# Attention probabilities turned by DMA as two 16-bit halves, in a decoder layer

**Trace summary.** One profiled execution on the slowest core, in us unless ns is written; L12 is line 12 of the kernel. 1 busy time (PEld: TensorE's weight loads), 2 busy tenths in 40 slices (PEclk: granted clock), 3 DMA queues, 4 the chain that ended last, 5 costly groups with the idle time before them and its releaser, 6 DMA issues.

```text
span 2106.2 us, 29666 instructions
## 1 busy us (share of the span) xinstructions
PE 2030.5 (96%) x9424; PEld 1667.0 (79%) x9424; DVE 1445.5 (69%) x2731; ACT 831.2 (39%) x1630; POOL 319.2 (15%) x278
## 2 busy tenths in 40 slices
PE   5999989999899999978999999999999999999999
PEld 4788868888788877856788888888888888888887
DVE  4777867778677877755786667666666666666664
ACT  3555535555455546543332222222222222222222
POOL 3112212122111221211011011010111010110100
PEclk8999999999999999988999999999999999999999
DMA  6111011110111111121021112121221121212112
GB/s 160 60 40 40 26 36 40 44 41 20 42 44 40 35 35 35 40 53 38 6 50 50 49 53 56 37 48 48 50 60 37 45 49 48 60 37 48 49 26 80
DMA packets 175939, 97.79 MB, mean 46 GB/s; under 512 B 72448, under 2 KB 159232, under 8 KB 175872
## 3 DMA queue, kind: packets, MB, share of 16 engines
q1 hardware_dynamic: 175872, 97.05, 17.8%
HBM read 79.44 MB, written 4.98 MB: 40 GB/s over the span
## 4 chain that ended last, share of the span: by engine, by line
PE 50%; DVE 0%; ACT 0%; issue 0%
PE bank L183 16%; PE bank L185 16%; PE bank L184 16%; PE bank L387 0%; DVE x L1428 0%; DVE act_buf L1414 0%; DVE inter_lo L1421 0%; ACT inter_hi L1356 0%; DVE act_buf L1411 0%
## 5 line engine op out<-in xcount | busy, mean ns | idle before, releaser
L934 ACT ACTIVATE pT_hi<-bank 128x512 fp32r<-128x512 f32 x272 | 162.4, 597 | 302.1 <-PE bank L763 297.9
L1345 ACT ACTIVATE act_buf<-bank 128x512 f32<-128x512 f32 x128 | 76.5, 598 | 514.5 <-PE bank L185 501.2
L1074 DVE TENSOR_TENSOR pT_lo<-bank,pT_hi 128x512 fp32r<-128x512 f32 x272 | 187.4, 689 | 129.6 <-ACT pT_hi L934 124.4
L363 POOL TENSOR_TENSOR dq_w<-dq_turned,scale_cols 128x512 f32<-128x512 f16 x90 | 106.2, 1180 | 862.5 <-DMA dq_turned<-dq_codes 529.9
L1402 DVE SCALAR_TENSOR_TENSOR act_buf<-act_buf,bank 128x512 f32<-128x512 f32 x128 | 88.0, 687 | 205.2 <-ACT act_buf L1345 205.2
L1057 DVE TENSOR_REDUCE neg_max<-bank 128x1 f32<-128x512 f32 x272 | 186.4, 685 | 36.5 <-PE bank L185 31.8
L763 PE MATMUL bank<-ident,prob 128*128 128x128 f32 x1088 | 168.1, 278 | 37.7 <-DVE pT_lo L1074 37.5
L910 ACT ACTIVATE prob<-bank,neg_max 128x512 f32<-128x512 f32 x272 | 186.2, 685 | 45.2 <-DVE neg_max L1057 44.2
L763 PEld LDWEIGHTS bank<-ident,prob 128*128 128x128 f32 x1088 | 137.2, 143 | 80.6 <-issue 47.7
L183 PE MATMUL bank<-wd_hi,inter_hi 128*128 128x512 f32 x512 | 199.4, 389 | 1.5 <-DVE x L1428 1.5
L185 PE MATMUL bank<-wd_hi,inter_lo 128*128 128x512 f32 x512 | 199.2, 389 | 0.0
(11 more groups left out here) (158 smaller groups left out, 4580.2 us busy)
## 6 DMA issues: line engine op xcount, KB each, us to landing
scale_cols<-scales_T SPq DMA_DIRECT2D x384, 64.0 KB, 3.3
wq_st<-in_L_attn_Wq_dram SPq DMA_DIRECT2D x64, 256.0 KB, 3.0
wo_st<-in_L_attn_Wo_dram SPq DMA_DIRECT2D x64, 256.0 KB, 2.7
x<-in_x_dram SPq DMA_DIRECT2D x4, 1024.0 KB, 10.0
packed<-L_ffn_gate_W_packed_dram SPq DMA_DIRECT2D x16, 256.0 KB, 2.9
packed<-n_L_ffn_up_W_packed_dram SPq DMA_DIRECT2D x16, 256.0 KB, 3.0
packed<-L_ffn_down_W_packed_dram SPq DMA_DIRECT2D x16, 256.0 KB, 4.2
out_dram<-x SPq DMA_DIRECT2D x3, 1024.0 KB, 4.3
```

The costliest lines, as they stand in the source:

```text
L363: pool.tensor_tensor(dq[2][n % 2], dq[1][n % 2], scale_cols[:, n % 3, :], ALU.mult).then_inc(dq_weight, 1)
L934: act.activation(pT[p][0][:, :, j * P:(j + 1) * P], ps_t[:].rearrange("p (c n) -> p c n", c=NT), ACT.Copy)\
L1074: dve.tensor_tensor(pT[p][1][:, :, j * P:(j + 1) * P], ps_t[:].rearrange("p (c n) -> p c n", c=NT), f32(pT[p][0][:, :, j * P:(j + 1) * P]) ...
```

**Timings so far.**

| | us |
|---|---|
| Time, median of 3 runs (2107.0 to 2110.65) | 2110.27 |
| The profiled execution's own time | 2108.01 |
| Span of the profiled execution | 2106.2 |
| TensorE busy in the span | 2030.5 (96%) |
| VectorE / ScalarE / GpSimd busy | 1445.5 / 831.2 / 319.2 |
| TensorE's wait in the first 60 us for the transposed scales (3 times, GpSimd scaling them) | 8.4 |

**Task.**

```python
q = (x @ Wq + bq).reshape(B, S, 16, 128);  k = x @ Wk + bk;  v = x @ Wv + bv
attn = softmax(einsum('bnhd,bmd->bnhm', q, k) / sqrt(128))
x = x + einsum('bnhm,bmd->bnhd', attn, v).reshape(B, S, 2048) @ Wo + bo
...
attention = softmax(einsum('bnd,bmd->bnm', query, key))       # from ctx_1024
x = x + einsum('bln,bmn->blm', layernorm(x), attention)
...
gate, up = xt @ Wg.T, xt @ Wu.T                               # Wg, Wu, Wd dequantised
gelu = tanh(0.7978845608 * (gate + 0.044715 * gate**3)) * gate * 0.5 + gate * 0.5
x = x + (gelu * up) @ Wd.T
```

**Modification.** The probabilities are no longer transposed by TensorE. VectorE writes the scaled probabilities (times 16384) as a float16 tile and the remainder as a second float16 tile; one DMA transpose from the SyncE queue turns the 128 x 1024 pair; ScalarE widens the high half and GpSimd the low half into the float32r pair. GpSimd also scales each row sum ahead of VectorE's reciprocal. `prob` and the 16-bit pair have two buffers each, the turned pair four. SyncE's loop over heads is unrolled, and its queue now holds the transposes beside the weight loads. The bank that the transposes used goes to the value product, which no longer shares one with the queries.

Three more parts: the block scales are turned in the last batch instead of at the start, and loaded as columns by one DMA for each unit instead of four; the first dequantised units start two iterations earlier and sit at other steps; in the feed-forward stage one ScalarE function `Gelu_apprx_tanh` and one VectorE product replace square, tanh and three VectorE passes.

```diff
+            prob = sb("prob", [P, 2, S])
+            prob16 = sb("prob16", [P, 2, 2, S], F16)
+            turned16 = sb("turned16", [P, NT, 2 * NT, P], F16)
...
+                def turn_probabilities(b, h, j):              # SyncE
+                    n = tiles_before(b, h, j)
+                    sp.wait_ge(p_split, START + n + 1)
+                    if n >= NT:
+                        sp.wait_ge(pt_hi_made, START + n - NT + 1)
+                        sp.wait_ge(pt_lo_made, START + n - NT + 1)
+                    sp.dma_start_transpose(turned16[:, j], prob16[:, j % 2].rearrange("p a n -> p (a n)"))\
+                      .then_inc(p_turned[j], 16)
...
+                def scale_sum(b, h, p, j):                    # GpSimd
+                    pool.wait_ge(exp_made, START + tiles_before(b, h, j + 1))
+                    pool.tensor_tensor(rsum14[:, p, j:j + 1], rsum[:, p, j:j + 1], scale_col[:], ALU.mult)\
+                        .then_inc(rsum_scaled, 1)
+                def turned_lo(b, h, p, j):                    # GpSimd
+                    pool.wait_ge(p_turned[j], turn_count(b, h))
...
+                    pool.tensor_tensor(pT[p][1][:, :, j * P:(j + 1) * P], turned16[:, j, NT:2 * NT, :],
+                                       scale_col[:].unsqueeze(2).to_broadcast((P, NT, P)), ALU.mult)\
+                        .then_inc(pt_lo_made, 1)
...
-                            for c in range(NT):               # TensorE
-                                mm = pe.transpose(ps_t[:, c * P:(c + 1) * P], prob[:, p, j, c * P:(c + 1) * P],
-                                                  ident[:])
-                            mm.then_inc(t_mm, 1)
...
+                def turned_hi(b, h, p, j):                    # ScalarE
+                    act.wait_ge(p_turned[j], turn_count(b, h))
...
+                    act.activation(pT[p][0][:, :, j * P:(j + 1) * P], turned16[:, j, 0:NT, :], ACT.Copy,
+                                   scale=1.0 / P_SCALE).then_inc(pt_hi_made, 1)
...
                 def normalise(b, h, p, j):                    # VectorE
-                    dve.wait_ge(exp_made, START + tiles_before(b, h, j + 1))
-                    dve.reciprocal(rinv[:, p, j:j + 1], rsum[:, p, j:j + 1]).then_inc(rsum_inv, 1)
+                    dve.wait_ge(rsum_scaled, START + tiles_before(b, h, j + 1))
+                    dve.reciprocal(rinv[:, p, j:j + 1], rsum14[:, p, j:j + 1]).then_inc(rsum_inv, 1)
                     dve.wait_ge(rsum_inv, tiles_before(b, h, j + 1))
-                    dve.tensor_scalar(prob[:, p, j, :], prob[:, p, j, :], rinv[:, p, j:j + 1], None, ALU.mult)\
-                       .then_inc(p_normed, 1)
+                    if j > 1:
+                        dve.wait_ge(p_turned[j - 2], turn_count(b, h))
+                    elif not (isinstance(b, int) and b == 0 and isinstance(h, int) and h == 0):
+                        dve.wait_ge(p_turned[j + 2], turn_count(b, h - 1))
+                    dve.tensor_scalar(prob16[:, j % 2, 0, :], prob[:, j % 2, :], rinv[:, p, j:j + 1], None,
+                                      ALU.mult).then_inc(p_hi16_made, 1)
+                    dve.wait_ge(p_hi16_made, tiles_before(b, h, j + 1))
+                    dve.scalar_tensor_tensor(out=prob16[:, j % 2, 1, :], in0=prob[:, j % 2, :],
+                                             scalar=rinv[:, p, j:j + 1], in1=prob16[:, j % 2, 0, :],
+                                             op0=ALU.mult, op1=ALU.subtract).then_inc(p_split, 1)
...
                         if at_work(i, 1, H + 1):
                             minus_max(b, i - 1, 1 - par, j)
+                        if j == 0 and at_work(i, 2, H + 1):
+                            normalise(b, i - 2, par, NT - 1)
+                        if j > 0 and at_work(i, 1, H + 1):
+                            normalise(b, i - 1, 1 - par, j - 1)
...
-                    act.activation(act_buf[n][:], product_banks(g, b, n)[0][:], ACT.Square).then_inc(sq_made, 1)
+                    act.activation(act_buf[n][:], product_banks(g, b, n)[0][:], ACT.Gelu_apprx_tanh)\
+                       .then_inc(gelu_made, 1)
```

More of the change, by code:

```diff
@@ L79, in decoder_layer @@
         ps_s = psum[4:6]
-        ps_t = psum[6]
-        ps_qv = psum[7]
+        ps_pv = psum[6]
+        ps_q = psum[7]
         x = keep("x", [P, B * NT, D])
@@ L86, in decoder_layer @@
         zero_col = keep("zero_col", [P, NT])
+        scale_col = keep("scale_col", [P, 1])
         stats = keep("stats", [P, NT, 6])
@@ L144, in decoder_layer @@
         exp_made = sem("exp_made")
+        rsum_scaled = sem("rsum_scaled")
         rsum_inv = sem("rsum_inv")
-        p_normed = sem("p_normed")
-        t_mm = sem("t_mm")
+        p_hi16_made = sem("p_hi16_made")
+        p_split = sem("p_split")
+        p_turned = [sem(f"p_turned{n}") for n in range(4)]
         pt_hi_made = sem("pt_hi_made")
@@ L169, in decoder_layer @@
         gu_mm = sem("gu_mm")
[L170 to L173, removed]
+        gelu_made = sem("gelu_made")
         v_made = sem("v_made")
@@ L331, in load_columns @@
                 sp.wait_ge(dq_weight, START + u - 2)
[L332 to L345, removed]
+            m, j = (k // NCH, k % NCH) if k < 2 * NCH else (2, k - 2 * NCH)
+            src = scales_T[m].rearrange("(u q f) -> u q f", q=4, f=512)[g * NCH + j]
+            cols = scale_cols[:, n % 3, :]
+            sp.dma_start(cols, src.unsqueeze(1).to_broadcast((4, BLK, 512))).then_inc(cols_loaded[n % 3], 16)
         def turn_codes(sp, dq, g, n):
@@ L477, in decoder_layer @@
             ITEMS_AFTER = (VALT, XQ, XK, VAL)
-            ITEM_BANK = [ps_qv] * 4 + [ps_s[0], ps_s[1], ps_qv, ps_qv, ps_s[0], ps_s[1], ps_t]
+            ITEM_BANK = [ps_q] * 4 + [ps_s[0], ps_s[1], ps_q, ps_q, ps_s[0], ps_s[1], ps_pv]
+            P_SCALE = 16384.0
             HALVES = (0, 1), (2, 3)
-            UNIT0 = H - UNITS
+            UNIT0 = H - UNITS - 2
             assert (UNIT0 - LOOP0) % 2 == 0
@@ L487, in decoder_layer, with turn_count, turned_tiles @@
             first_sets = (wg0, wu0, wd0)
+            def turn_count(b, h):
+                return START + (b * (H + 1) + h + 1) * 16
+            def turned_tiles(i, par, j):
+                tiles = [(2, j + 1)] if j < NT - 1 else [(1, 0)]
+                if isinstance(i, int) and i == 2 and j == 0:
+                    tiles = [(2, 0)] + tiles
+                return [(i - lag, par if lag == 2 else 1 - par, t) for lag, t in tiles if at_work(i, lag, H + 1)]
             def item_at(i, j):
@@ new lines, in iteration @@
+                def iteration(b, i, more):
+                    par = i % 2
+                    if not more and i == LOOP0 - 1:
+                        keep_scales()
+                    for j in range(NT):
+                        if j == 0 and 0 <= i - 2 <= H:
+                            turn_probabilities(b, i - 2, NT - 1)
+                        if j > 0 and 0 <= i - 1 <= H:
+                            turn_probabilities(b, i - 1, j - 1)
+                        if j == 0:
+                            if at_work(i, -2, H):
+                                load_wq(b, i + 2, par)
+                            elif more and i + 2 < H + 2:
+                                load_wq(b, i + 2, par, H)
+                        if j == 1 and at_work(i, 2, H):
+                            sp.wait_ge(wo_lo_made, last_use(b, H, i - 2))
+                            sp.dma_start(wo_st[:, par], wo_dram[:, i - 2, :]).then_inc(wo_loaded[par], 16)
+                        if j == 1 and unit_at(i, more) is not None:
+                            n = unit_at(i, more)
+                            load_columns(sp, 0, n, ORDER[n])
+                            turn_codes(sp, hn_dq, 0, n)
@@ L569, in _ @@
                 for i in (-2, -1):
-                    iteration(0, i, i % 2, True)
+                    iteration(0, i, True)
                 for b in range(1, B):
                     load_x(b)
-                for i in (0, 1):
-                    iteration(0, i, i % 2, True)
+                iteration(0, 0, True)
                 with nc.allow_non_contiguous_dma(reason="scales"):
@@ L578, in _, with keep_scales @@
                                      src.rearrange("(n p) k -> p n k", p=P)).then_inc(scales_loaded, 16)
[L579 to L583, removed]
+                def keep_scales():
+                    sp.wait_ge(scales_out, 3)
+                    for n in range(3):
+                        turned = scale_cols[:, n, :]
+                        if n < 2:
+                            kept = scales_T[n].rearrange("(n q f) -> q n f", q=4, f=512)
+                        else:
+                            kept = scales_T[n].rearrange("(p f) -> p f", f=512)
+                        sp.dma_start(kept, turned).then_inc(scales_kept, 16)
+                    sp.wait_ge(scales_kept, 48)
                 def batch(b, more):
                     if not more:
```

(135 more changed lines are left out.)

95 lines of the change are left out of this document (28 added, 67 removed).

**Predicted.** The prediction took TensorE to set the pace, with the two-buffer transpose ring nearly level in attention. It summed 2110 - 156 (transposes) - 8 (start) + 34 (stalls) to about 1980 us, range 1925 to 2075.

**Effect.** New time over old: 0.974, so faster.

The changed kernel takes 2052.89 us (median of 4 runs, 2051.0 to 2057.21) against 2108.64 us for the kernel before on the same chip: a ratio of 0.974 (95% interval 0.9719 to 0.9761), 56 us faster where 130 had been forecast. The profiled execution took 2052.3 us, its span is 2050.5.

The account below looks back on a forecast made before the run.

Parts of the forecast that it names:

- VectorE keeps its 2.35 us a tile: Attention: VectorE swaps a 689 ns subtraction for a similar second pass, so 2.35 us a tile stay, nine tenths of 2.65.
- TensorE sheds 1088 transposes: Attention: TensorE loses 1088 weight loads of 143 ns, 155.6 us all on the path; a tile falls from 3.2 to 2.65 us.
- GpSimd near 2 us a tile: Attention: GpSimd gains 1.18 us a tile and the small scaling of the sum; with its present 0.66 it stays near 2 us.
- The wide transpose: SyncE's 1024-column transpose in attention: 2.4 us of issue, 3.5 us to landing, SyncE almost as full as TensorE.
- the ring of two buffers: Attention: transpose landing, two passes and handovers, shared by two buffers, need about 2.55 us a tile, nearly level with TensorE.
- Slower by a late transpose: Attention: transpose lands after 6 us, ring takes 3.8 us a tile, 272 tiles gain 0.6 us each; about 2270 us; slower 0.12.
- The fused Gelu is worth nothing: Feed-forward stage: TensorE is busy 500.00 of 500 us with unchanged matmuls, so relieving ScalarE and VectorE gains nothing.
- 34 us of stalls: Attention: stalls and refills of the transpose chain at batch changes, counted as 20 to 45 us, entered as 34.
- the 8 us of the start: Start of the kernel: most of a wait of 8.4 us for the scales goes away, entered as 8 us saved.

**Why the gain was 56 us and not 130.**

The main cause: VectorE, and no longer TensorE, sets the pace of attention in the changed kernel, because VectorE's two passes over the probabilities are stretched beside GpSimd's new work, from 485 and 750 ns to 725 and 991 on average, 131 us in all. With GpSimd's widening cut to a few columns, and VectorE's list as it was, the kernel took 2001 us instead of 2053. With VectorE's second pass cut instead, it took 2001 us too. So 52 us of the missing gain come from this. The transposes were also priced too high, by about 34 us.

- **VectorE keeps its 2.35 us a tile, since a second pass replaces a subtraction of about the same cost.** This step failed. VectorE was busy 95.81 of 100 us with about 35 tiles, 2.74 us each. The exchange alone is small, 750 ns for 689. What was left out of the sum is that the old subtraction read a PSUM bank, and the new passes have all their tensor operands in SBUF, where they ran longer beside GpSimd, now busy 80 of 100 us instead of 21. 90 of the 131 us lie beside GpSimd's widening, 36 beside its splits of the weights. Before, 266 of the 272 scaling passes took 485 to 490 ns, as only ten ran beside a GpSimd pass for over half of their time.
- **TensorE sheds 1088 transposes, 155.6 us.** This term was too large. In the middle of a batch, with TensorE full, a head took 12.87 us with its 16 transposes and 11.09 without them (in both of the cut kernels): 1.78 us less, where 155.6 us are 2.29 a head. Over 68 heads that makes about 121 us, an estimate from the middle of the batches. The forecast counted the 143 ns of each weight load in full, but the loads overlap other work: in the kernel before, one transpose started about 110 ns behind the other (300 to 440 us). So TensorE's own list takes 2.77 us a tile, and not the 2.65 that the forecast had.
- **GpSimd near 2 us a tile.** It came to 79.94 us for 35 tiles, 2.3 us; the widening is 1.13 us as read off, but the scaling of one column, taken as small, is 0.51 us. It is held up in turn: with VectorE's second pass cut it took 0.22.
- **The wide transpose: 2.4 us of issue, 3.5 to landing, and SyncE almost as full as TensorE.** Wrong in size, to the good: 1.23 and 3.1 us. The queue waited 284 us for VectorE between 60 and 700 us; the ring of two buffers held VectorE up almost only in the last batch, 24.4 us.
- **Slower by a late transpose, 2270 us.** It did not happen: landings of over 5 us came, but 7 times in 272.
- **The fused Gelu is worth nothing.** Right: VectorE shed 75 us of 330 in 500 us of that stage, and the whole stage gave 1.5 us.
- **34 us of stalls.** Within what was forecast, if the other terms are put right: 2109 - 121 - 8 = 1980 would be free of stalls, and with the stretch cut away the time is 2001, so about 21 are left, at batch changes and in the last batch. This sum takes the 8 us of the start as forecast; what the start saved, and what the earlier dequantisation did in the last batch, no run shows.

The 73 us between forecast and result are thus about 52 for the stretch of VectorE and 34 for the transposes, less 13 for fewer stalls. That the time still fell inside the range of 1925 to 2075 us is the width of the range, and not the working.

The page "SBUF — State Buffer" of the Trainium skill, section "Who interferes with whom", has the rule: VectorE and GpSimd share a port pair; a VectorE instruction with two SBUF inputs contends there with a GpSimd instruction that reads SBUF, and one in a two-port mode contends too. The trace agrees for the second pass, which has two tensors from SBUF: 751 ns without a wide GpSimd pass beside it and 1373 with one. The maximum, which reads PSUM and has no such input, stayed at 679. The first pass reads one tensor and went from 487 to 931 ns; whether it ran in a two-port mode, no row names.

**What to carry to other kernels.**

When work moves to GpSimd, don't add up each engine's busy time alone: look which VectorE instructions have all their tensor operands in SBUF, for these took nearly twice as long on average beside a wide GpSimd pass, while those that read PSUM did not change. Moving the same widening to ScalarE, which had room (65 of 100 us), kept all the work and took 2010 us instead of 2053. An engine that a change leaves nine tenths full by the sum has no room for a stretch, and an instruction whose duration spreads (485 to 1377 ns for the same work) is the sign to look for its neighbour in the timeline. And price the work that an engine sheds by how far apart its instructions start, not by the row of an engine that overlaps it: the transposes were worth 1.78 us a head, and not 2.29.

**What the runs showed of the hardware.**

- A DMA transpose of 128 x 1024 16-bit elements took 1.23 us of the issuing queue where 128 x 512 took 1.19, and 3.1 us to landing against 2.3.
- A GpSimd product of 128 x 1 elements took between 183 and 719 ns, 513 on average, where VectorE's reciprocal of the same shape took 151. The 13 that met no VectorE instruction took 191 on average, the 243 that ran mostly beside VectorE's second pass 542.
- The stretch went with the wide GpSimd passes: VectorE's second pass took 751 ns on average in the 142 tiles where it ran mostly beside GpSimd's product of 128 x 1, and 1373 in the 105 where a 128 x 512 pass ran beside it for over half of the time.
- The stretch needs no transposes by DMA: a GpSimd pass with a result that nothing reads, set beside each tile in the kernel before, raised VectorE's scaling pass from 487 to 1116 ns.
